# Six transfers in place of eighteen for the log decay's pieces, another layout of the row buffers, and a new order table

**Profiler page.** The page is one execution under the profiler, slowest core; times in us unless marked ns, Lnnn a source line. Parts: engine busy times, 40 slices in busy tenths (PEclk is TensorE's granted clock), DMA queues, the critical chain, the costliest instruction groups (busy, mean ns, idle before and its releaser), DMA issues. The chain is left out here.

```text
span 7603.0 us, 135165 instructions
## 1 busy us (share of the span) xinstructions
PE 6723.6 (88%) x46213; PEld 3600.8 (47%) x46213; DVE 4925.7 (65%) x12234; ACT 4888.9 (64%) x8762; POOL 3446.5 (45%) x3264
## 2 busy tenths in 40 slices
PE   4999999999999999999999999999999985788887
PEld 2444444444444444444444444444444443455547
DVE  2677777777777777777777777777777775222228
ACT  4777777777777777777777777777777763333331
POOL 2344444444444444444444444444444433677770
PEclk9999999999999999999999999999999997999999
DMA  7000000000000000000000000000000000111119
GB/s 144 11 17 17 17 17 17 17 17 17 17 17 17 17 17 16 16 16 16 16 16 16 16 16 16 16 16 16 16 15 15 9 9 7 42 42 52 35 41 299
DMA packets 196023, 222.69 MB, mean 29 GB/s; under 512 B 54507, under 2 KB 168793, under 8 KB 191251
## 3 DMA queue, kind: packets, MB, share of 16 engines
q1 hardware_dynamic: 99986, 155.48, 7.5%
q10 hardware_dynamic: 53312, 31.04, 1.8%
q0 software_dynamic: 42048, 27.52, 1.3%
HBM read 102.00 MB, written 124.62 MB: 30 GB/s over the span
## 5 line engine op out<-in xcount | busy, mean ns | idle before, releaser
L881 ACT ACTIVATE rel<-psum 128x768 f32<-128x768 f32 x1728 | 1391.4, 805 | 816.6 <-PE psum L712 809.6
L724 PE MATMUL psum<-scr,gt 128*64 128x384 f32 x6912 | 1546.5, 524 | 74.5 <-ACT osb L889 52.0
L616 POOL TENSOR_TENSOR col<-col,half 128x4 f32<-128x4 f32 (+1 forms) x640 | 654.0, 1024 | 1261.7 <-DVE col L1263 812.5
L711 PE MATMUL psum<-st 128*128 128x384 f16 x3456 | 1166.6, 338 | 8.5 <-POOL st L639 8.5
L712 PE MATMUL psum<-sw,st 128*128 128x384 f16 x3456 | 1149.3, 333 | 0.0
L885 ACT ACTIVATE scr<-rel 128x768 f32<-128x768 f32 x1184 | 998.3, 843 | 37.4
L975 ACT ACTIVATE el<-psum 128x512 f32<-128x512 f32 x1152 | 668.3, 595 | 478.0 <-PE psum L817 356.9
L711 PEld LDWEIGHTS psum<-st 128*128 128x128 f16 x3456 | 338.3, 98 | 1197.7 <-issue 898.9
L1248 DVE TENSOR_TENSOR el<-el,x 128x1024 f32<-128x1024 f32 x576 | 859.8, 1497 | 56.0 <-ACTq L980 39.9
L1433 POOL DMA_INDIRECT expert_out<-yo,xin x720 | 699.7, 972 | 253.3 <-issue 209.9
L508 POOL DMA_INDIRECT expert_in<-xp,slot_s x594 | 597.5, 1006 | 461.7 <-DVE xp L1333 279.3
(11 more groups left out here) (252 smaller groups left out, 12635.0 us busy)
## 6 DMA issues: line engine op xcount, KB each, us to landing
xd<-in_x SPq DMA_DIRECT2D x64, 576.0 KB, 7.2
xin<-expert_in SPq DMA_DIRECT2D x120, 198.0 KB, 2.4
expert_out<-zero SPq DMA_DIRECT2D x32, 576.0 KB, 9.3
tokens_mid<-tok SPq DMA_DIRECT2D x32, 576.0 KB, 8.3
yg<-expert_out SPq DMA_DIRECT2D x32, 576.0 KB, 5.9
t<-tokens_mid SPq DMA_DIRECT2D x32, 576.0 KB, 7.5
out<-of ACTq DMA_DIRECT2D x64, 288.0 KB, 6.2
expert_in<-blank ACTq DMA_DIRECT2D x4, 2970.0 KB, 36.3
```

What stands on the lines that cost most here:

```text
L616: pool.tensor_tensor(dst, src, half[:, 0:dst.shape[-1]], ALU.pow).then_inc(S[done], 1)
L711: pe.matmul(o, st[me][:, q * P:(q + 1) * P], st[me][:, pb * PB:(pb + 1) * PB], start=True, stop=False)
L724: ins = pe.matmul(psum[C * h:C * h + C, 4, 0:PB], gt[me][:, 2 * qp + h, :], scr[:, u % 2, h, :], start=(qp == 0), stop=(qp == QP - 1))
L881: act.activation(rel[:, u % 2], psum[:, 2 * (u % 2):2 * (u % 2) + 2, 0:PB], ACT.Relu).then_inc(S["rel"], 1)
```

**Starting point.**

| what | value |
|---|---|
| time, median of 3 runs (lowest to highest) | 7612.31 us (7605.48 to 7613.78) |
| the profiled execution's own time | 7604.72 us |
| its span | 7603.0 us |
| TensorE (PE) busy | 6723.6 us, 88% of the span |
| VectorE (DVE) busy | 4925.7 us, 65% |
| ScalarE (ACT) busy | 4888.9 us, 64% |
| GpSimd (POOL) busy | 3446.5 us, 45% |
| transfers from `dl` to `dr` | 576, that is 18 in each of 32 steps |
| first and last of stage `d` | 290.7 and 6411.8 us from the start |

**Task.**

```python
# L0: every pixel against every pixel
s = relu(einsum('bcp,bcq->bpq', xn, xn)) ** 2
out = einsum('bpq,bcq->bcp', s, g)
# L1: state-space layer, 8 heads
dt = softplus(dt + dt_bias)
dA = exp(dt * -exp(A_log))
def step(state, inp):
    dA_t, dt_t, B_t, C_t, x_t = inp
    state = state * dA_t[:, :, None, None] + (dt_t[:, :, None] * x_t)[..., None] * B_t[:, None, None, :]
    y = einsum('bhpn,bn->bhp', state, C_t)
    return (state, y)
# L2: eight experts, one for each token
```

**Patch.**

`dl` and `dr` become one buffer per lane group, and in `dr` the lane moves inside the head, so that a row of one piece holds heads x lanes x tokens. With that, one transfer moves a partition block of a whole lane group: four transfers for the first group and two for the second, each group's issued as soon as its own `dl_done` count is there, and each group with a semaphore of its own. Stage `d` waits for the group that its tile lies in, and its right operand is now read in four runs of 128. On ScalarE the first `d` also waits until both groups' pieces are written. The table `ORDER` is new throughout; `ON_DVE` has 15 units where it had 17.

```diff
-            dl = sb1("dl", [P, LANES, P], BF16)
-            dr = sb1("dr", [P, LANES, HEADS, P], BF16)
+            dl = [sb1(f"dl{k}", [P, n, P], BF16) for k, (g, n) in enumerate(LANE_GROUPS)]
+            dr = [sb1(f"dr{k}", [P, HEADS, n, P], BF16) for k, (g, n) in enumerate(LANE_GROUPS)]
...
-            dr_in = sem1("dr_in")
+            dr_in = [sem1(f"dr_in{k}") for k in range(len(LANE_GROUPS))]
...
-                    sp.wait_ge(S["dl_done"], n0["dl_done"] + len(LANE_GROUPS))
-                    for c in range(TILES):
-                        of, k = 32 * (c % 4), c // 4
-                        sp.dma_start(dr[of + PIECES * HEADS:of + PIECES * HEADS + PIECES, k, :, :],
-                                     dl[of:of + PIECES * HEADS, k, :]).then_inc(dr_in, 16)
+                    for i, (g, n) in enumerate(LANE_GROUPS):
+                        sp.wait_ge(S["dl_done"], n0["dl_done"] + i + 1)
+                        for of in range(0, 32 * min(4, TILES - 4 * g), 32):
+                            sp.dma_start(dr[i][of + PIECES * HEADS:of + PIECES * HEADS + PIECES, :, :, :]
+                                         .rearrange("p h k t -> p (h k t)"),
+                                         dl[i][of:of + PIECES * HEADS, :, :].rearrange("p k t -> p (k t)"))\
+                              .then_inc(dr_in[i], 16)
...
-                        if k == 0:
-                            pe.wait_ge(dr_in, 16 * TILES * bi)
                         c, hf = divmod(k, 2)
-                        rows, j = slice(32 * (c % 4), 32 * (c % 4) + 32), c // 4
+                        rows, i, j = slice(32 * (c % 4), 32 * (c % 4) + 32), c // 4 // 4, c // 4 % 4
+                        if hf == 0 and c % 16 == 0:
+                            pe.wait_ge(dr_in[i], 16 * min(4, TILES - c) * bi)
                         pe.matmul(bank, ident_h[:, :], mid(late[:, :], 4, P), start=True, stop=False, skip_group_check=True)
-                        ins = pe.matmul(bank, dl[rows, j, :],
-                                        dr[rows, j, 4 * hf:4 * hf + 4, :].rearrange("p h t -> p (h t)"),
+                        ins = pe.matmul(bank, dl[i][rows, j, :], dr[i][rows, 4 * hf:4 * hf + 4, j, :],
                                         start=False, stop=True, skip_group_check=True)
...
+                        if k == 0:
+                            act.wait_ge(S["dl_done"], n0["dl_done"] + len(LANE_GROUPS))
...
-            ON_DVE = {1, 10, 11, 31, 33, 34, 35, 36, 37, 38, 39, 40, 41, 44, 45, 46, 50}
+            ON_DVE = {12, 16, 17, 34, 35, 36, 37, 38, 40, 41, 42, 43, 45, 49, 51}
```

Of the table, the units from the end of `sp2` to the second `d` (before: units 13 to 25, after: units 15 to 24):

```diff
-                "ip:11 ip:12 ip:13 scat:9 ip:14 ip:15 ip:16 scat:10 ip:17 sp1:0 scat:11 scat:12 bc:0 scat:13 sp2:0",
-                "",
-                "scat:14 g:0 sp3:0 gn0:0 bc:1 bc:2 scat:15 bc:3 scat:16 scat:17",
-                "",
-                "xp:0 g:1 gn0:1 cl:0 xp:1 cum:0",
-                "bc:4 xp:2",
-                "xtr:0 g:2 cl:1 xpp:0",
-                "skip:0 xpp:1 g:3 gn1:0 xp:3 xp:4 g:4",
-                "",
-                "xpp:2 gn2:0 xpp:3 split:0 ds:0",
-                "d:0 st:0",
-                "st:1 ds:1 split:1",
-                "gn4:0 d:1 yib:0 hh:0 xtr:1",
...
+                "sp2:0",
+                "sp3:0 bc:0 bc:1 bc:2",
+                "scat:15 bc:3 cl:0",
+                "cum:0 scat:16 g:0 scat:17 g:1",
+                "gn0:0 gn0:1",
+                "g:2 bc:4 xp:0 xp:1 cl:1",
+                "",
+                "gn1:0 d:0 g:3",
+                "gn2:0 xpp:0 g:4 xpp:1",
+                "d:1 gn4:0 xp:2 d:2 xp:3 ds:0",
```

More of the change, by code:

```diff
@@ L392, in _ @@
                     link(dve.tensor_scalar(delta[:, :], delta[:, :], rowf[:, 4:5], -1.0, ALU.mult, ALU.mult))
-                    for k in range(LANES):
-                        dve.tensor_copy(dr[:, k, :, :], bt_(delta[:, :], P))
-                    dve.memset(dl[:, :, :], 0.0)
+                    for k, (g, n) in enumerate(LANE_GROUPS):
+                        for j in range(n):
+                            dve.tensor_copy(dr[k][:, :, j, :], bt_(delta[:, :], P))
+                        dve.memset(dl[k][:, :, :], 0.0)
                     dve.tensor_copy(ident_h[:, :], ident[:, :])
@@ L446, in build @@
-                "ip:8 xn:4 scat:8 ip:9 ip:10 xt:3 xt:4",
-                "ip:11 ip:12 ip:13 scat:9 ip:14 ip:15 ip:16 scat:10 ip:17 sp1:0 scat:11 scat:12 bc:0 scat:13 sp2:0",
-                "",
-                "scat:14 g:0 sp3:0 gn0:0 bc:1 bc:2 scat:15 bc:3 scat:16 scat:17",
-                "",
-                "xp:0 g:1 gn0:1 cl:0 xp:1 cum:0",
-                "bc:4 xp:2",
-                "xtr:0 g:2 cl:1 xpp:0",
-                "skip:0 xpp:1 g:3 gn1:0 xp:3 xp:4 g:4",
-                "",
@@ L483, in build @@
-                "lg:0 xl2:4",
-                "",
-                "rk:0",
-                "",
[53 rows of a table added]
                 "",
             ]
-            ON_DVE = {1, 10, 11, 31, 33, 34, 35, 36, 37, 38, 39, 40, 41, 44, 45, 46, 50}
+            ON_DVE = {12, 16, 17, 34, 35, 36, 37, 38, 40, 41, 42, 43, 45, 49, 51}
             PREP = {"gn0", "gn1", "gn2", "gn4", "hh", "split", "xtr", "gx", "nrm", "val"}
@@ L1191, in stage @@
                                                       op0=ALU.mult, op1=ALU.add))
-                        dve.tensor_scalar(dl[rows, g:g + n, :].rearrange("p k t -> p (k t)"), cr[rows, w], rowf[rows, 4:5],
+                        dve.tensor_scalar(dl[k][rows, :, :].rearrange("p k t -> p (k t)"), cr[rows, w], rowf[rows, 4:5],
                                           rowf[rows, 5:6], ALU.mult, ALU.add).then_inc(S["dl_done"], 1)
```

**Effect.** The edit saved 3.0% of the run time.

The changed kernel takes 7383.23 us (median of 8 runs, 7381.88 to 7389.77) where the kernel before takes 7612.93 us (8 runs, 7605.48 to 7614.06): 0.9703 of the time, 95% interval 0.9692 to 0.9713, about 230 us less. The profiled execution took 7381.36 us.

What follows compares the result with a forecast made beforehand. TensorE was taken to bound the pipelined steps (busy 175.9 of 191 us). 32 x (8.15 + 1.5) = 309 us at most, less some 30, gave 7612 - 280 = 7332; predicted 7330 us, 7270 to 7420 in 8 of 10 cases.

Steps and rivals of the forecast that it cites:

- the mechanism that was forecast: At each step's first `d`, TensorE's wait for transfers into `dr`, 260.8 us in 32 waits, goes with four transfers needed.
- the gain: At each step's first `d`: 8.15 us of waiting plus 1.5 us of lower clock, over 32 steps, 309 us at most.
- what is given back: Some 30 us taken off the 309 us, for lost catching up, other waits from the new table and more ScalarE squares.
- The wait goes altogether: Before the first `d`: some 17 us from the first decay sum, splitting, issue and landing need about 7, so no wait.
- The clock, 1.5 us a step: Matmuls behind the `dr` stall run at a lower clock, four `av` taking 1.55 us against 0.87; estimated loss 1.5 us.
- I take off some 30 us: Deduction from the 309 us for the lost catching up, the new table's other waits and two more ScalarE squares a step.
- The first reason: VectorE and ScalarE used the stall at the first `d` to catch up; part of the some 30 us taken off.
- The wait that the prediction expected to grow, for `el`: TensorE's wait for VectorE's `el`, 80.0 us before, named as an example of other waits the new table makes.
- The way to the other side: New table starves TensorE in later units by about 10 us a step, ending at 7640 us; slower by over 0.2%: 0.04.

**Why the prediction was right, and where its sum was off.**

**What made the kernel faster** is that six transfers stand in place of eighteen: with the six transfers and the split waits, and the old order table, the kernel took 7288.4 us against 7615.1 before, while the new table with the eighteen transfers and their one wait took 7935.6 (a single run). TensorE's wait for the pieces in `dr`, 260.8 us before, is 3.4 us after the change. The direction, and the mechanism that was forecast, were right; 7330 us was forecast and 7383 came, within the range of 7270 to 7420. Two terms of the sum were off, in opposite directions: the gain was put some 12 us too small, and what is given back some 65 us too small.

**"The wait goes altogether": right, with less to spare than thought.** The prediction counted some 17 us from the first decay sum to the first `d`, of which splitting the sums, issuing four transfers and their landing need about 7. In the trace after it is 13.0 us (3093.63 to 3106.62). Splitting the first group's four lanes takes VectorE 3.8 us there (3096.26 to 3100.03), not the 2.2 us that were put down for it; about that much lies, in the trace before, between the decay sum of the second group, which is a single lane, and the first issue (3008.48 to 3010.73). By estimate, with four issues of 0.75 us and the 1.4 us that the last of the eighteen took to land before, the pieces are there at about 3104.4, 2.2 us before they are read. With the new table, making the first `d` wait for all six transfers took 7549.5 us, and sixteen transfers for the first group instead of four took 7661.2. So in the new table both the split and the number are needed; in the old one the trace of the kernel of 7288.4 us shows all six issued 5.2 us before the first `d`, which would make the split needless there.

**The clock, 1.5 us a step: too small.** The prediction added to the wait what the matmuls behind it lose at a lower clock. They did run at the lower level (granted clock 0.50, that is 1.2 GHz). Taking the stall away with the order table unchanged lowered TensorE's busy time by 60.2 us, 1.9 us a step; so 260.8 + 60.2, or 321 us, was to be had, where the prediction had 309 at most.

**"I take off some 30 us": the step that failed.** This was what the sum gave back, for three reasons: VectorE and ScalarE had used the stall to catch up, the new table makes other waits, and two more squares a step fall to ScalarE, "which has room". It was 95 us. The first reason does not hold: with the old table almost nothing was given back, as idle time fell by 255.2 us for a wait of 260.8, and the waits for `el`, `osb` and `scr` stayed within 0.4 us of where they were. The new order table together with its list of squares costs the rest: the changed kernel and the one with the old table differ in nothing else, and take 7383.2 and 7288.4 us. The wait that the prediction expected to grow, for `el`, fell from 80.0 to 14.9 us; those for `osb` (52.0 to 122.7 us) and `scr` (13.7 to 65.3 us) grew. Both stand ahead of the `av` matmuls, where TensorE is fed by ScalarE's copies (`osb`) and VectorE's squares (`scr`). The wait for `osb` goes mostly with the list of squares, which gives ScalarE two more: with the new list it is 122.7 us in the new order and 132.6 in the old, with the old list 66.9 and 52.0. So TensorE waits for ScalarE where these copies are due, though ScalarE is busy for only 67% of the span. What share of the 95 us that makes, and which stages bring the wait for `scr`, is open: exchanging only the list of squares made either order slower by 495 us or more (7878.1 and 7796.1 us), with some 337 us of waiting for `scr`.

**The way to the other side** was that the new table would starve TensorE by about 10 us a step, at its PSUM banks or behind ScalarE's new wait. It costs about 3 us a step on average (95 / 32). ScalarE's new wait ahead of the first `d` cost nothing that can be seen: the kernel of 7288.4 us, with the old table, has it too.

**What to carry to other kernels.**

Where a busy engine waits for a row of small transfers, count the issues on the queue's track before the bytes: here an issue took 0.7 us whether it moved 6 or 24 KB, and a layout in which one transfer covers a whole group took the wait away. A change that puts a layout and a new schedule together is to be measured apart: the schedule here cost 95 of the 327 us that the transfers brought, and was hidden behind their gain. The order of the stages and the division of the squares could not be exchanged singly here: either mixture was some 500 us slower.

**What the runs showed of the hardware that was not expected.**

The price of a stall in the clock hardly depended on its length. With the same new table, TensorE's busy time was 6650.9 us without the stall ahead of the first `d`, and 6723.5, 6728.7 and 6724.7 us with stalls of 3.1, 6.3 and 15.0 us a step (the last from a single run): 73 to 78 us more, 2.3 to 2.4 us a step, each time. So the shortest of these stalls cost in busy time three quarters of what it cost in waiting (72.6 against 95.6 us). Nor is the changed kernel free of this: behind a wait of 2.25 us for `osb`, four `av` matmuls took 1.55 us in place of 0.87.
